# Two PSUM banks for the seven-product multiplication; alpha, v and H kept in PSUM

### Which function is being tuned?

```python
Xw = X @ Wv + bv
e = leaky_relu(Xw @ aw[:d] + (Xw @ aw[d:])[:, None] + ab, 0.2)
alpha = A * exp(e)
T = alpha / (alpha.sum(-1, keepdims=True) + 1e-12)
H = X @ Wk[0] + bk[0] + (T @ X) @ Wk[1] + bk[1] + (T @ T @ X) @ Wk[2] + bk[2]
out = layernorm(X + relu(H))
```

### Which lines change?

All seven products of one pair of row blocks (r = 0) now run before those of the other (r = 1), and use the two banks of `ps_a` alone. The two banks of `ps_b` hold alpha of two row blocks at a time, from the exponential to its low part, so alpha's high and low parts are made per block. v and H are written over the PSUM bank they are made from, and their readers read PSUM; a bank of `ps_u` is therefore free only when the residual has been formed (`y_done` in place of `h_done`). The squares of the layer norm go to a tile of their own (`junk`), and the orders of TensorE, VectorE, ScalarE and GpSimd are laid anew. Graphs 0, 14 and 15 keep alpha in SBUF.

```diff
+        def alpha_of(g4, b):
+            return ps_b[:, b % 2, :] if in_psum(g4) else alpha[:, b, :]
...
             def m1(g4, u, r):
...
-                    pe.wait_ge(c21_done, fast(g4, 2 * r - 2))
-                three(ps_a[:, r, 0:CW], quarter(xT_hi[u], 0, 0, r), quarter(xT_lo[u], 0, 0, r), w_hi[:, 0, 0, :],
+                    pe.wait_ge(c21_done, fast(g4, 2 * r))
+                three(ps_a[:, 0, 0:CW], quarter(xT_hi[u], 0, 0, r), quarter(xT_lo[u], 0, 0, r), w_hi[:, 0, 0, :],
                       w_lo[:, 0, 0, :], start=True).then_inc(m1_done, 2)
...
             def m2(g4, u, r):
...
-                    pe.wait_ge(c12_done, fast(g4, 2 * r - 2))
-                three(ps_b[:, r, 0:CW], quarter(xT_hi[u], 0, 1, r), quarter(xT_lo[u], 0, 1, r), w_hi[:, 1, 0, :],
+                    pe.wait_ge(c12_done, fast(g4, 2 * r))
+                three(ps_a[:, 1, 0:CW], quarter(xT_hi[u], 0, 1, r), quarter(xT_lo[u], 0, 1, r), w_hi[:, 1, 0, :],
                       w_lo[:, 1, 0, :], start=True).then_inc(m2_done, 2)
...
             def apply_1(...)
-                        pe.wait_ge(h_done, done(g4, b - 3))
+                        pe.wait_ge(y_done, done(g4, b - 3))
...
             def step(g4, u, fast_next=True):   # TensorE
-                both(m2, g4 + 8, u)
-                both(m6, g4 + 8, u)
-                both(m5, g4 + 8, u)
-                both(m7, g4 + 8, u)
-                apply_2(g4, u, 0)
-                both(m4, g4 + 8, u)
-                apply_2(g4, u, 1)
-                both(m3, g4 + 8, u)
+                m7(g4 + 8, u, 0)
+                apply_2(g4, u, 0, FRONT)
+                apply_2(g4, u, 1, FRONT)
+                m4(g4 + 8, u, 0)
+                m3(g4 + 8, u, 0)
+                apply_2(g4, u, 0, BACK)
+                apply_2(g4, u, 1, BACK)
+                m1(g4 + 8, u, 1)
+                m2(g4 + 8, u, 1)
                 apply_2(g4, u, 2)
+                m6(g4 + 8, u, 1)
                 apply_2(g4, u, 3)
+                m7(g4 + 8, u, 1)
+                m5(g4 + 8, u, 1)
                 apply_1(g4 + 4, 1 - u, 0)
+                m4(g4 + 8, u, 1)
+                m3(g4 + 8, u, 1)
                 apply_1(g4 + 4, 1 - u, 1)
+                if fast_next:
+                    m1(g4 + 12, 1 - u, 0)
+                    m2(g4 + 12, 1 - u, 0)
                 apply_1(g4 + 4, 1 - u, 2)
                 if fast_next:
-                    both(m1, g4 + 12, 1 - u)
+                    m6(g4 + 12, 1 - u, 0)
+                    m5(g4 + 12, 1 - u, 0)
                 apply_1(g4 + 4, 1 - u, 3)
...
             def exponential(g4, u, b):
+                if in_psum(g4):
+                    act.wait_ge(al_ready, done(g4, b - 1))
...
+            def alpha_low_block(g4, u, b):
+                dve.wait_ge(alh_ready, done(g4, b + 1))
+                nc.vector.tensor_tensor(al_lo[u][:, b, :], alpha_of(g4, b), al_hi[u][:, b, :].bitcast(F32),
+                                        ALU.subtract).then_inc(al_ready, 1)
...
             def combine(...)
-                    nc.vector.scalar_tensor_tensor(v[:, b, :], banks[:, b % 2, 0:D], rcp[u][:, b:b + 1],
+                    nc.vector.scalar_tensor_tensor(banks[:, b % 2, 0:D], banks[:, b % 2, 0:D], rcp[u][:, b:b + 1],
                                                    c_one[u][:, b, 0:D], ALU.mult, ALU.add).then_inc(v_done, 1)
...
+            def one_block(g4, u, b):   # row sum, reciprocal and combine of one row block
...
             def v_low(...)
-                nc.vector.tensor_tensor(v_lo_of(g4)[:, rows, :], v[:, rows, :],
+                nc.vector.tensor_tensor(v_lo_of(g4)[:, rows, :], banks[:, :, 0:D],
                                         v_hi_of(g4)[:, rows, :].bitcast(F32), ALU.subtract).then_inc(v_ready, 2)
...
             def residual(g4, b):
-                nc.vector.scalar_tensor_tensor(y_of(g4)[:, b, :], h[:, b, :], 0.0, x_in_of(g4)[:, b, :], ALU.max,
+                nc.vector.scalar_tensor_tensor(y_of(g4)[:, b, :], ps_u[:, b, 0:D], 0.0, x_in_of(g4)[:, b, :], ALU.max,
                                                ALU.add, accum_out=y_sum[:, b:b + 1]).then_inc(y_done, 1)
...
             def step(g4, u, fast_next=True):   # VectorE
+                one_block(g4, u, 3)
+                c22(g4 + 8, u, 0)
                 v_low(g4, u, 1)
                 times_adj(g4 + 4, 1 - u, 0)
+                c12(g4 + 8, u, 0)
+                times_adj(g4 + 4, 1 - u, 1)
+                alpha_low_block(g4 + 4, 1 - u, 0)
+                alpha_low_block(g4 + 4, 1 - u, 1)
+                hidden(g4, u, 0)
+                times_adj(g4 + 4, 1 - u, 2)
+                c11(g4 + 8, u, 1)
+                times_adj(g4 + 4, 1 - u, 3)
+                residual(g4, 0)
+                alpha_low_block(g4 + 4, 1 - u, 2)
+                alpha_low_block(g4 + 4, 1 - u, 3)
...
+                one_block(g4 + 4, 1 - u, 2)
+                v_low(g4 + 4, 1 - u, 0)
```

More of the change, by code:

```diff
@@ L487, in _, with step @@
             low_sums(8, 0)
-            def step(g4, u, first=False, block_next=False, sums_ahead=True):
-                if first:
+            def step(g4, u, first=False, block_next=False):
+                if not block_next:
                     sum_x(g4 + 12, 1 - u)
+                if not first:
+                    norm(g4 - 4, 1)
                 if block_next:
@@ L496, in step @@
                     low_quarters(g4 + 12, 1 - u)
+                add_bias(g4 + 8, u, 0, 0)
+                mean(g4, 0)
+                if not block_next:
                     low_sums(g4 + 12, 1 - u)
[L498 to L504, removed]
                 low_g2(g4 + 8, u, 1)
+                add_bias(g4 + 8, u, 1, 1)
+                mean(g4, 1)
+                add_bias(g4 + 8, u, 0, 1)
                 add_bias(g4 + 8, u, 1, 0)
[L507 to L510, removed]
                 low_g2(g4 + 8, u, 0)
+                norm(g4, 0)
             step(0, 0, first=True)
@@ L519, in _ @@
             for g in range(LOOP_TO, G - 3):
-                step(4 * g, g % 2, block_next=g == G - 4, sums_ahead=g < G - 5)
-            norm(LAST4 - 12, 0)
+                step(4 * g, g % 2, block_next=g == G - 4)
             norm(LAST4 - 12, 1)
@@ L756, in _ @@
                 apply_1(0, 0, b, sources=ALL[2:])
-            def both(m, g4, u):
-                m(g4, u, 0)
-                m(g4, u, 1)
+            FRONT, BACK = ALL[:2], ALL[2:]
             products_a(4, 1, ALL[1:])
             apply_2(0, 0, 0)
[L764 to L767, removed]
-            apply_2(0, 0, 2)
[L769 to L772, removed]
@@ L773, in _ @@
-            apply_1(4, 1, 0)
-            both(m3, 8, 0)
-            apply_1(4, 1, 1)
+            m1(8, 0, 0)
+            m2(8, 0, 0)
+            apply_2(0, 0, 1, FRONT)
+            m6(8, 0, 0)
+            apply_2(0, 0, 1, BACK)
+            m5(8, 0, 0)
+            m7(8, 0, 0)
+            apply_2(0, 0, 2)
+            m4(8, 0, 0)
+            m3(8, 0, 0)
+            apply_2(0, 0, 3, FRONT)
+            m1(8, 0, 1)
+            m2(8, 0, 1)
+            apply_2(0, 0, 3, BACK)
+            m6(8, 0, 1)
@@ L776, in _ @@
+            m5(8, 0, 1)
+            apply_1(4, 1, 0, FRONT)
+            m7(8, 0, 1)
+            apply_1(4, 1, 0, BACK)
+            apply_1(4, 1, 1, FRONT)
+            m4(8, 0, 1)
+            m3(8, 0, 1)
+            apply_1(4, 1, 1, BACK)
+            m1(12, 1, 0)
+            m2(12, 1, 0)
             apply_1(4, 1, 2)
-            both(m1, 12, 1)
+            m6(12, 1, 0)
             apply_1(4, 1, 3)
+            m5(12, 1, 0)
             def step(g4, u, fast_next=True):
-                both(m2, g4 + 8, u)
-                both(m6, g4 + 8, u)
-                both(m5, g4 + 8, u)
-                both(m7, g4 + 8, u)
-                apply_2(g4, u, 0)
-                both(m4, g4 + 8, u)
-                apply_2(g4, u, 1)
-                both(m3, g4 + 8, u)
+                m7(g4 + 8, u, 0)
[7 more added lines that the diff above has]
+                m2(g4 + 8, u, 1)
@@ L814, in _ @@
                 apply_2(TWO, 1, b)
+            products_a(LAST4, 1, [1])
             for b in ALL[:3]:
                 apply_1(ONE, 0, b)
-            products_a(LAST4, 1, [1])
             apply_1(ONE, 0, 3)
             products_a(LAST4, 1, ALL[2:])
-            for sources in (ALL[:2], ALL[2:]):
-                for b in ALL[:3]:
+            for sources in (FRONT, BACK):
+                for b in ALL[:2]:
                     apply_2(ONE, 0, b, sources)
+            apply_2(ONE, 0, 2)
             free_banks = [ps_b[:, 0, :], ps_b[:, 1, :], ps_a[:, 0, :], ps_a[:, 1, :]]
@@ L917, in exponential, with alpha_high_block @@
                     act.wait_ge(si_spread, 4 * g4)
+                if in_psum(g4):
+                    act.wait_ge(al_ready, done(g4, b - 1))
+                elif b == 0 and not first:
                     act.wait_ge(al_ready, g4)
```

(173 more changed lines are left out.)

126 lines of the change are left out of this document (59 added, 67 removed).

### What does the profiler show before the change?

The page is one execution under the profiler, slowest core; times in us unless marked ns, Lnnn a source line. Parts: engine busy times, 40 slices in busy tenths (PEclk is TensorE's granted clock), DMA queues, the critical chain, the costliest instruction groups (busy, mean ns, idle before and its releaser), DMA issues.

```text
span 350.7 us, 7386 instructions
## 1 busy us (share of the span) xinstructions
PE 322.7 (92%) x2270; PEld 310.3 (88%) x2270; DVE 309.3 (88%) x584; ACT 253.8 (72%) x532; POOL 257.0 (73%) x314
## 2 busy tenths in 40 slices
PE   8988899989989989899898989989899899999991
PEld 8876898989979979799897979979799899999991
DVE  2797987988999899998989989899998989997964
ACT  3658557668787778778787786778778869587753
POOL 1849589989797997979799797997979492812223
PEclk9999999989999999999999999999999999999998
DMA  7635042262352415334262543315335250623013
GB/s 262 279 120 151 3 179 93 77 232 83 140 193 102 170 61 212 120 120 161 75 228 75 171 158 120 150 60 210 120 126 187 109 178 15 233 104 133 3 61 120
DMA packets 13773, 47.25 MB, mean 135 GB/s; under 512 B 1839, under 2 KB 3637, under 8 KB 11701
## 3 DMA queue, kind: packets, MB, share of 16 engines
q1 hardware_dynamic: 11029, 38.84, 31.8%
q10 hardware_dynamic: 2720, 8.13, 6.0%
HBM read 38.54 MB, written 8.42 MB: 134 GB/s over the span
## 4 chain that ended last, share of the span: by engine, by line
PE 74%; DVE 17%; ACT 3%; issue 2%; POOL 2%; DMA 1%; POOLq 0%; DVEq 0%; ACTq 0%
DVE v_lo L1207 10%; PE ps_u L675 9%; PE ps_u L691 8%; PE ps_u L679 8%; PE ps_u L677 8%; PE ps_u L692 7%; PE ps_u L693 7%; PE ps_a L591 3%; PE ps_a L592 3%; PE ps_a L593 3%; PE ps_b L591 3%; PE ps_b L593 3%; PE ps_b L592 3%; DVE c_one L1151 2%; DVE alpha L1174 2%
## 5 line engine op out<-in xcount | busy, mean ns | idle before, releaser
L691 PE MATMUL ps_u<-v_hi,al_hi 128*128 128x256 f32 x240 | 68.9, 287 | 16.4 <-DVE v_lo L1207 16.4
L675 PE MATMUL ps_u<-g_hi,al_hi 128*128 128x258 f32 x240 | 70.0, 292 | 3.2 <-DVE al_lo L1180 2.8
L679 PE MATMUL ps_u<-g_hi,al_lo 128*128 128x258 f32 x240 | 68.2, 284 | 0.0
L677 PE MATMUL ps_u<-g_lo,al_hi 128*128 128x256 f32 x240 | 68.2, 284 | 0.0
L692 PE MATMUL ps_u<-v_lo,al_hi 128*128 128x256 f32 x240 | 67.7, 282 | 0.0
L693 PE MATMUL ps_u<-v_hi,al_lo 128*128 128x256 f32 x240 | 67.5, 281 | 0.0
L691 PEld LDWEIGHTS ps_u<-v_hi,al_hi 128*128 128x128 f32 x240 | 45.2, 188 | 20.7 <-DVE v_lo L1207 20.7
L1174 DVE SCALAR_TENSOR_TENSOR alpha<-alpha,factors,adj_in 128x512 f32<-128x512 f32 x64 | 56.5, 922 | 3.7 <-ACT alpha L919 3.7
L927 ACT ACTIVATE al_hi<-alpha 128x1024 fp32r<-128x1024 f32 x32 | 33.9, 1063 | 28.3 <-DVE alpha L1174 18.3
L675 PEld LDWEIGHTS ps_u<-g_hi,al_hi 128*128 128x128 f32 x240 | 46.0, 192 | 5.3 <-issue 2.4
L1229 DVE SCALAR_TENSOR_TENSOR y<-w_raw,x_in 128x256 f32<-128x256 f32 x60 | 49.4, 870 | 0.9 <-ACT res L951 0.8
(11 more groups left out here) (190 smaller groups left out, 923.8 us busy)
## 6 DMA issues: line engine op xcount, KB each, us to landing
adj_in<-adjT_dram SPq DMA_DIRECT2D x16, 1024.0 KB, 4.9
x_in<-x_dram SPq DMA_DIRECT2D x15, 512.0 KB, 3.3
xT_raw<-xT_dram SPq DMA_DIRECT2D x14, 512.0 KB, 3.2
out_dram<-res ACTq DMA_DIRECT2D x14, 512.0 KB, 4.3
si_wide<-si_row SPq DMA_DIRECT2D x15, 256.0 KB, 3.5
w_raw<-Wk_dram SPq DMA_DIRECT2D x2, 256.0 KB, 3.5
s_raw<-xT_dram SPq DMA_DIRECT2D x1, 512.0 KB, 4.8
xT_raw<-x_dram SPq DMA_DIRECT2D x1, 512.0 KB, 4.1
```

The lines of the kernel that those rows point to most:

```text
L675: nc.tensor.matmul(bank[:, 0:U1], al_hi[u][:, j, cols], g2_hi[u][:, j, :], start=j == 0, stop=False)
L677: nc.tensor.matmul(bank[:, 0:D], al_hi[u][:, j, cols], g2_lo[u][:, j, :], start=False, stop=False)
L679: end = nc.tensor.matmul(bank[:, 0:U1], al_lo[u][:, j, cols], g2_hi[u][:, j, :], start=False, stop=j == NB - 1)
L691: nc.tensor.matmul(bank, al_hi[u][:, j, cols], v_hi[:, j, :], start=j == 0, stop=False)
```

### How long did it take before?

| | before |
|---|---|
| median of 3 runs | 353.68 us (353.66 to 353.71) |
| profiled execution: own time | 352.45 us |
| profiled execution: span, 7386 instructions | 350.7 us |
| TensorE (PE), matmuls | 322.7 us busy, 92% |
| VectorE (DVE) | 309.3 us, 88% |
| ScalarE (ACT) | 253.8 us, 72% |
| GpSimd (POOL) | 257.0 us, 73% |
| mean granted TensorE clock | 0.992 |
| chain that ended last | PE 74%, DVE 17%, ACT 3%, issue 2%, POOL 2%, DMA 1% |

### Faster or slower?

Run time went down by 8.1%.

The changed kernel takes 324.91 us (324.73 to 325.13, 4 runs) beside 353.69 us (353.66 to 353.71) for the kernel before: ratio 0.9187, 95% interval 0.9171 to 0.9203.

What follows compares the result with a forecast made beforehand. TensorE and VectorE were both taken as nearly full, with TensorE's stops for the low parts of v as the removable loss: 353.7 - 16.4 (stops gone) + 3 (given back) = 340 us, range 335 to 348.

Steps and rivals of the forecast that it cites:

- That VectorE and TensorE were both nearly full and TensorE stopped for the low parts of v: Steady 20.96 us step of the kernel before: both engines nearly full, TensorE standing still 16.4 us in 11 stops.
- The new prices of VectorE: VectorE with an operand in PSUM: low part of v about 0.75 us, residual 0.48, alpha's product 0.76.
- the forecast 3.1 us net a step: VectorE per step: 3.7 us freed by PSUM operands, some 0.6 given back for a row-sum group and smaller alpha low parts.
- So the floor is the 16.4 us of stops gone: TensorE, same work: its stops for the low parts of v, 16.4 us in all, vanish from the 353.7 us.
- this second term: Two-bank product waits, alpha's two rounds, ps_u banks freed after the residual: a few tenths us in 12 steps, 3 us back.
- the sum: Whole kernel: 353.7 - 16.4 + 3 = 340 us.
- The rival by which ten exposed hand-overs a step would make it slower: Two-bank hand-overs exposed 0.25 us in ten places, 2.5 us a step against 1.4 won: 367 us; slower given 0.09.

### Why the kernel got faster, and why the forecast was short

The kernel became 28.8 us faster (353.69 to 324.91 us) because VectorE's operations no longer slow down beside GpSimd, and TensorE therefore no longer stops. What shows it is a run of the old kernel, with its old order, in which GpSimd's work of eight steps was cut to two columns (the rest of its results is left out): in those steps a low part of v fell from a mean of 1780 to 683 ns, a residual from 940 to 435 ns, the step from 20.96 to 19.0 us, TensorE's lost time from 2.09 to 0.14 us a step, and the kernel to 336.1 us. Moving v alone to PSUM in the old kernel gave 681 ns and 336.9 us. The new order alone, with v, H and alpha in SBUF and the waits of the two banks kept, took 356.2 us, 0.9% more than before.

The Trainium skill, page "SBUF — State Buffer", section "Who interferes with whom", says that a VectorE instruction with two SBUF inputs contends with a GpSimd instruction that reads SBUF, and that one with at most one SBUF input, outside the two-port modes, does not. The 1780, 683 and 681 ns here agree.

Point by point:

- That VectorE and TensorE were both nearly full and TensorE stopped for the low parts of v: right.
- The new prices of VectorE: right, and a little too high. Forecast 0.75 us for a low part of v, 0.48 for a residual, 0.76 for alpha's product; measured 0.68, 0.41, 0.75. The old ones were means over the whole span; in the steady part the low part of v cost 1.78 us, not 1.51, and even that is the mean of one of 0.68 us and one of 2.88 us, which runs beside a long instruction of GpSimd and holds TensorE up. So more was freed than the forecast 3.1 us net a step: VectorE's work fell from about 19.9 us a step (95% of 20.96) to about 15.4 (82% of 18.88).
- The gain taken as the 16.4 us that TensorE's waits for the low parts of v add up to, "So the floor is the 16.4 us of stops gone": this step failed. TensorE got back 26.8 us. The profile's list of waits counts only the time in which no matmul is drawn, and a matmul is drawn 0.28 to 0.34 us long while the next can start after 0.12 to 0.18. In the kernel before, a step's stop for v cost 1.74 us where the list had 1.47, and two shorter stops (0.15 and 0.20 us) did not appear; a stop for alpha's low part near 72 us, with slower matmuls behind it, went as well. By start-to-start gaps TensorE lost about 32.3 us in the whole span, not the 20.8 that all its waits add up to; after the change it lost 5.5 us. The floor could have been read from the timeline before: 96 matmuls a step at 0.12 us and 42 at 0.176 make 18.9 us, against a step of 20.96. The Trainium skill, page "Perfetto Trace Analysis", section "Identifying the Most-Contended Engine", says that the busy share of matmuls is not a good measure of how close a kernel is to roofline, because pipelined instructions look smaller in the trace. That it is a poor measure this trace bears out, with 92% busy and some 32 us lost; the reason differs, since here matmuls are drawn longer than they are spaced (0.28 against 0.12 us).
- Giving back 3 us to hand-overs of two banks, to alpha's two rounds and to banks freed after the residual: this second term failed too, and measured nothing. From 32 to 280 us of the changed trace TensorE has no gap above 0.05 us beyond its steady spacing. With 26.8 and 0 in place of 16.4 and 3 the sum gives 326.9 us, beside the 324.9 measured. The rival by which ten exposed hand-overs a step would make it slower (367 us) is refuted by the same count.
- What the sum did not have: the score row's way out to memory and back. In the steady steps of the kernel before 10.7 us lay between turning the row and the exponential that needs it; the new order leaves 7.1 to 7.4. Between the landing of the row and its use lay 4.0 to 5.2 us before, and 0.0 to 1.5 us after. With the order kept and only alpha put back in SBUF, that ring of transfers, exponential, alpha and sums took 20.1 us and the kernel 343.3 us; with all three tiles back 356.2. In that last run the exponential waited 11.1 us for that row in 7 stops and 5.1 us for the low parts of alpha; in the kernel before it waited for neither. The order by itself spends that slack, and longer pieces then close the ring.

How the parts add up: with the order kept, putting back v alone took 330.6 us, H alone 326.8, alpha alone 343.3, so 5.6, 1.8 and 18.4 us, 25.9 in sum; all three together cost 31.3. In the old order v's place is worth 16.1 us; in the new one 5.6, of which 2.5 us are one stop in the first graph and little recurs (a step of 19.0 in place of 18.9 us). So place and order can each hide the low parts of v, while alpha, in the new order, needs the place. Alpha in PSUM needs the two banks that the pairwise products leave free, so a run with all three tiles in PSUM and the old order could not be made, v and H together were not tried in the old order, and what the order gives beyond those banks stays open.

### What carries over to other kernels?

Where an operation's time differs between stretches with a busy and an idle GpSimd, look for two inputs in SBUF, and at single durations, since a mean can mix them (0.68 and 2.88 us here). One operand in PSUM can then bring it back to its undisturbed time, as it did with the low part of v: 681 ns. Take what an engine lost from the start-to-start spacing of its instructions, not from its busy share or its waits, when its instructions overlap. And before an order is laid anew, look for rings that close once a step through a transfer: their slack shows as time between a landing and its use, in no wait at all.

### What else the runs showed

GpSimd was slowed in its turn. With the new order and v, H and alpha in SBUF its busy time was 260.9 us, with the three in PSUM 219.5 us, for the same 314 instructions.

With the order kept, the score row's round trip (turned row to exponential) took 6.4 to 9.9 us in runs whose bytes and issues are the same, leaving out the last graph (5.0 to 5.2 us). The 2 KB store was followed by the load that waits for it after 2.0 us in the kernel before (154.95 to 156.98), after 3.0 us in the changed kernel (162.24 to 165.24) and after 3.7 us with alpha alone back in SBUF (150.74 to 154.41). With the order alone its steps alternated. Where the 1 MB load of A had been issued 1.8 to 2.2 us before the store, it landed 5.0 to 6.2 us after the store's issue, and the row's load followed after 5.6 to 5.8 us; where it had been issued 4.4 to 4.5 us before, these were 0.9 to 1.2 and 1.9 to 2.1 us. So the row's delay goes with the matrix load beside it. No run moved either of them alone, so that one causes the other is not shown.

In the kernel before, between 70 and 72 us, TensorE was busy for 0.95 of 2 us while it waited for a low part of alpha, and from 72 to 76 us its granted clock was 0.57 to 0.58, partly the lower of its two levels (1.2 and 2.4 GHz); a matmul of 256 columns then followed the last by 0.21 to 0.22 us in place of 0.12. The rows below are of that stretch (PE, PEld, DVE, ACT and POOL busy, clock, DMA share, GB/s). Some 14 matmuls at 0.095 us more made it a loss of 1.3 us, which the changed kernel, without the stop, does not have.

```profile
70.00:72.00 2.00, 0.95 (x6) 0.75 (x6) 1.87 (x4) 1.87 (x5) 1.60 (x4) 1.00 0.93 381
72.00:74.00 2.00, 1.64 (x7) 1.64 (x8) 2.00 (x7) 1.11 (x3) 1.51 (x3) 0.57 0.21 87
74.00:76.00 2.00, 2.00 (x13) 2.00 (x12) 2.00 (x3) 2.00 (x4) 2.00 (x3) 0.58 0.80 217
```
